# Attention scores and row maxima in three shared PSUM units, with the causal mask of the maxima made by an identity product

### What is the reference?

```python
Q = (x @ WQ + bQ)...; K = ...; V = ...          # [4, 16, 2048, 16]
scores = einsum('bhqd,bhkd->bhqk', Q, K) / sqrt(16)
scores = where(causal, scores, -100000.0)
A = softmax(scores, axis=-1)
Z = einsum('bhqk,bhkd->bhqd', A, V)
out = einsum('bhsd,de->bse', Z, WO) + 16 * bO
...
x = x + attn(xn, ...) + ffn(xn, ...)            # xn = layernorm(x)
```

### What does the change do?

Scores and maxima now share three PSUM units of two banks, taken in turn in TensorE's order of work; the turned maxima and z have a bank of their own. A score unit holds two heads, and one exponential reads both (up to 1,024 columns per partition instead of 512). A maxima job holds two heads as well, so that a reader takes up to 1,024 columns. Before, the reader of a row's last keys added a mask to its PSUM operand and reduced it in one instruction. Now the four diagonal tiles of a chunk form a job of their own: an identity product with a bf16 mask is written first (start) and the products are accumulated on it; all readers are plain reductions. The jobs are spread over the steps by count. The loop over groups is unrolled, with one list that gives the order of all engines, and VectorE, GpSimd and SyncE begin the attention stage after the projections' stores have landed. The arithmetic of the three bf16 parts is the same.

```diff
-                nc.gpsimd.memset(const["mask"][:], 0.0).then_inc(const_ready, 1)
+                nc.gpsimd.memset(const["mask32"][:], 0.0).then_inc(const_ready, 1)
...
-                nc.gpsimd.affine_select(out=const["mask"][:, 2 * CH - P:], in_=const["mask"][:, 2 * CH - P:], compare_op=ALU.is_ge,
-                                        fill=NEG, base=0, pattern=[[-1, P]], channel_multiplier=1).then_inc(const_ready, 1)
+                nc.gpsimd.affine_select(out=const["mask32"][:], in_=const["mask32"][:], compare_op=ALU.is_ge,
+                                        fill=NEG, base=0, pattern=[[0, TT], [-1, P]], channel_multiplier=1).then_inc(const_ready, 1)
                 nc.gpsimd.memset(vp[:, :, :, :, DH:DH + 1], 1.0).then_inc(const_ready, 1)
+                pool.wait_ge(const_ready, 7)
+                nc.gpsimd.tensor_copy(const["ident16"][:], ident[:]).then_inc(const["masks_set"], 1)
+                nc.gpsimd.tensor_copy(const["mask16"][:], const["mask32"][:]).then_inc(const["masks_set"], 1)
...
-RING = 2
-MW = 2 * CH
-SLOTS = 2
...
+UNITS = 3
 CUT = TT * (CB - 1)
 SETS = [(0, CUT), (CUT, KT)]
-def maximum_at(h, t):
-    t0, t1 = SETS[t >= CUT]
-    return GH * t0 + (t1 - t0) * h + t - t0
-NA = sum(pieces[0][1] < CUT for pieces in MAXIMA)
-LEAD = 12
+DIAGONAL, REST, SLOTS = 3, 4, 5
+def maxima(c):
+    for p in range(PAIRS):
+        yield ("diagonal", c, p, 0, 0)
+        yield ("odd", c, p, 0, 0)
+        if c == 0:
+            yield ("even", c, p, 0, 2)
+        if c > 1:
+            yield ("even", c, p, 0, 1)
+        for i in range(TT):
+            for k in range(c):
+                yield ("whole", c, p, i, k)
+FIRST_SET = [job for c in range(CB - 1) for job in maxima(c)]
+SECOND_SET = list(maxima(CB - 1))
+LEAD = 8
...
+def side_jobs(n):
 
     jobs = [[] for _ in range(NS)]
-    if has_prev:
-        jobs[Z_LAG].append(("z", CB - 1, True))
+    if n > 0:
+        jobs[Z_LAG].append(("z", n - 1, CB - 1))
     for c in range(CB - 1):
-        jobs[FIRST[c + 1] + Z_LAG].append(("z", c, False))
+        jobs[FIRST[c + 1] + Z_LAG].append(("z", n, c))
+    first = [("max", n + 1, job) for job in FIRST_SET]
+    second = [("max", n + 1, job) for job in SECOND_SET[:LEAD]]
+    cycle = [("max", n, job) for job in SECOND_SET[LEAD if n > 0 else 0:]] + [("negate", n, 1)]
+    cycle += first[:TURN_LAG] + [("turn", n, 1)] + first[TURN_LAG:] + [("negate", n + 1, 0)]
+    cycle += second[:TURN_LAG] + [("turn", n + 1, 0)] + second[TURN_LAG:]
...
+    passed, given = 0, 0
     for s, w in enumerate(room):
         passed += w
-        while given < len(cycle) and (spent + cost[given] / 2) * sum(room) <= passed * sum(cost):
-            if has_next or not cycle[given][2]:
+        while given < len(cycle) and (given + 0.5) * sum(room) <= passed * len(cycle):
+            if cycle[given][1] < QUADS:
                 jobs[s].append(cycle[given])
...
+def tensor_order():
+    order = [("max", 0, job) for job in FIRST_SET] + [("negate", 0, 0), ("turn", 0, 0)]
+    for n in range(QUADS):
+        for s, jobs in enumerate(side_jobs(n)):
+            if n or s:
+                value = [("value", n, s - 1) if s else ("value", n - 1, NS - 1)]
+            else:
+                value = []
+            order += [("score", n, s, 0)] + jobs[0::3] + [("score", n, s, 1)] + jobs[1::3] + value + jobs[2::3]
+    return order + [("value", QUADS - 1, NS - 1), ("z", QUADS - 1, CB - 1)]
+ORDER = tensor_order()
+def numbered(*kinds):
+    return {job: k for k, job in enumerate(job for job in ORDER if job[0] in kinds)}
+IN_UNITS = numbered("score", "max")
+SCORE = numbered("score")
+MAXIMUM = numbered("max")
+TURN_OR_Z = numbered("turn", "z")
+UNIT_JOBS = list(IN_UNITS)
...
-        sc = [ctx.enter_context(nc.psum_tensor(f"sc{k}", [P, CH], F32)) for k in range(3)]
-        ring = [ctx.enter_context(nc.psum_tensor(f"ring{k}", [P, MW], F32)) for k in range(RING)]
+        unit = [ctx.enter_context(nc.psum_tensor(f"unit{k}", [P, 2, CH], F32)) for k in range(UNITS)]
         pv = ctx.enter_context(nc.psum_tensor("pv", [P, CH], F32))
+        turned = ctx.enter_context(nc.psum_tensor("turned", [P, CH], F32))
...
-        def groups(eng, group):
-            group(0, 0, 0, False, True)
-            looped = (QUADS - 2) // 3
-            with eng.Fori(0, looped) as i:
-                group(3 * i + 1, i, 1, True, True)
-                group(3 * i + 2, i, 2, True, True)
-                group(3 * i + 3, i + 1, 0, True, True)
-            for n in range(3 * looped + 1, QUADS):
-                group(n, n // 3, n % 3, True, n + 1 < QUADS)
...
+        def projected(eng):
+            for per_chunk, sems in zip((1, 1, 4, QB), stored):
+                for u in range(2):
+                    eng.wait_ge(sems[u], 16 * per_chunk * NCH // 2)
...
-                        for h in range(GH):
-                            act.wait_ge(sc_ready, GH * (NS * n + s) + h + 1)
-                            if h == 0 and (has_prev or s >= 2):
+                        for p in range(PAIRS):
+                            act.wait_ge(sc_ready, SCORE["score", n, s, p] + 1)
+                            if p == 0 and NS * n + s >= 2:
                                 act.wait_ge(pv_done, NS * n + s - 1)
-                            nc.scalar.activation(pr[h // 2][s % 2][:, h % 2, q0:], sc[bank(u, s, h)][:, q0:], ACT.Exp).then_inc(exp_done, 1)
+                            k = IN_UNITS["score", n, s, p] % UNITS
+                            nc.scalar.activation(pr[p][s % 2][:, :, q0:], unit[k][:, :, q0:], ACT.Exp).then_inc(exp_done, 1)
...
+                def free_unit(job):
+                    k = IN_UNITS[job]
+                    if k >= UNITS:
+                        before = UNIT_JOBS[k - UNITS]
+                        if before[0] == "score":
+                            pe.wait_ge(exp_done, SCORE[before] + 1)
+                        else:
+                            pe.wait_ge(max_done, MAXIMUM[before] + 1)
+                    return unit[k % UNITS]
+                def score(n, s, p):
+                    u = n % 3
                     c, j = STEPS[s]
                     q0 = CH - width(c, j)
-                    if s > 0 or h > 2 or not (isinstance(n, int) and n == 0):
-                        pe.wait_ge(exp_done, GH * (NS * n + s) + h - 2)
-                    pe.matmul(sc[bank(u, s, h)][:, q0:], ks[u][:, h, j * P:(j + 1) * P], qs[u][:, h, c * CH + q0:(c + 1) * CH],
-                              start=True, stop=True).then_inc(sc_ready, 1)
-                def values(n, r, u, s):
+                    if s == 0 and p == 0:
+                        pe.wait_ge(m_landed, 16 * (2 * n + 1))
+                    if s == FIRST[CB - 1] and p == 0:
+                        pe.wait_ge(m_landed, 16 * (2 * n + 2))
+                    to = free_unit(("score", n, s, p))
+                    for e in range(2):
+                        h = 2 * p + e
+                        ins = pe.matmul(to[:, e, q0:], ks[u][:, h, j * P:(j + 1) * P], qs[u][:, h, c * CH + q0:(c + 1) * CH],
+                                        start=True, stop=True)
+                    ins.then_inc(sc_ready, 1)
+                def products(to, n, e, p, t, k0, keys, **group):
+                    h = 2 * p + e
+                    return pe.matmul(to, qs[n % 3][0:KROWS, h, t * P:(t + 1) * P], ks[n % 3][0:KROWS, h, k0 * P:k0 * P + keys], **group)
+                def maximum(n, job):
+                    kind, c, p, i, k = job
+                    if job == FIRST_SET[0]:
+                        pe.wait_ge(qk_loaded[n % 3], QKD * (n // 3 + 1))
+                    to = free_unit(("max", n, job))
+                    if kind == "diagonal":
+                        for e in range(2):
+                            pe.matmul(to[:, e, :], const["ident16"][:], const["mask16"][:].rearrange("p t k -> p (t k)"), start=True, stop=False)
+                        for t in range(TT):
+                            for e in range(2):
+                                ins = products(to[:, e, t * P:(t + 1) * P], n, e, p, TT * c + t, TT * c + t, P, start=False, stop=t == TT - 1)
+                    if kind == "odd":
+                        for e in range(2):
+                            products(to[:, e, 0:3 * P], n, e, p, TT * c + 3, TT * c, 3 * P, start=True, stop=True)
+                        for e in range(2):
+                            ins = products(to[:, e, 3 * P:], n, e, p, TT * c + 1, TT * c, P, start=True, stop=True)
+                    if kind == "even":
+                        for d in range(k):
+                            for e in range(2):
+                                ins = products(to[:, e, 2 * P * d:2 * P * (d + 1)], n, e, p, TT * (c + d) + 2, TT * (c + d), 2 * P, start=True, stop=True)
+                    if kind == "whole":
+                        for e in range(2):
+                            ins = products(to[:, e, :], n, e, p, TT * c + i, TT * k, CH, start=True, stop=True)
```

(174 more changed lines are left out.)

181 lines of the change are left out of this document (45 added, 136 removed).

### What does the profiler show before the change?

How to read it: one execution, slowest core, us unless ns; L and a number is a source line. 1 busy time by engine, 2 the same in 40 slices (tenths; PEclk the granted TensorE clock), 3 DMA queues, 4 the chain that set the end, 5 groups by cost and what they waited for, 6 DMA issues and landing times. The chain is left out here.

```text
span 2582.1 us, 45077 instructions
## 1 busy us (share of the span) xinstructions
PE 2427.4 (94%) x13088; PEld 982.8 (38%) x13088; DVE 1676.8 (65%) x3382; ACT 1400.1 (54%) x2950; POOL 423.0 (16%) x836
## 2 busy tenths in 40 slices
PE   7995599999999999999999999999999899999999
PEld 4552133333333333333333333333333255656566
DVE  5775588888878888788888788888887011111111
ACT  4441066676766766666676676767767721111110
POOL 5550411010111101011110111101111140303000
PEclk9996599999999999999999999999999999999999
DMA  6999902240413405043140422404000121222210
GB/s 213 295 292 222 140 22 35 44 72 7 73 26 54 71 6 74 10 68 50 30 74 5 73 29 51 72 6 73 6 8 9 43 93 66 82 65 65 65 65 32
DMA packets 135325, 179.78 MB, mean 70 GB/s; under 512 B 14450, under 2 KB 115204, under 8 KB 133060
## 3 DMA queue, kind: packets, MB, share of 16 engines
q1 hardware_dynamic: 132356, 171.91, 31.0%
q0 software_dynamic: 1248, 4.28, 0.5%
q10 hardware_dynamic: 1504, 0.92, 0.1%
HBM read 108.77 MB, written 68.16 MB: 69 GB/s over the span
## 5 line engine op out<-in xcount | busy, mean ns | idle before, releaser
L710 ACT ACTIVATE pr<-sc 128x512 f32<-128x512 f32 (+3 forms) x2560 | 1175.2, 538 | 606.5 <-PE sc L750 602.5
L822 DVE CUSTOM_DVE_ANT_0 ring<-ring,mask 128x640 f32<-128x640 f32 (+7 forms) x1024 | 901.4, 908 | 143.9 <-PE ring L732 129.0
L732 PE MATMUL ring<-ks,qs 96*128 96x512 bf16 (+3 forms) x2752 | 722.9, 347 | 62.5 <-DVE mx L822 25.6
L750 PE MATMUL sc<-qs,ks 99*128 99x512 bf16 (+3 forms) x2560 | 735.2, 354 | 31.3 <-ACT pr L710 13.3
L766 PE MATMUL pv<-pr,vq 128*32 128x512 f32 (+3 forms) x5120 | 604.7, 545 | 14.0 <-POOL pr L683 14.0
L820 DVE TENSOR_REDUCE mx<-ring 128x1 f32<-128x896 f32 (+4 forms) x512 | 489.2, 956 | 122.5 <-PE ring L732 114.6
L683 POOL TENSOR_SCALAR_AFFINE_SELECT pr<-pr 128x256 f32<-128x256 f32 x512 | 209.0, 408 | 1525.2 <-ACT pr L710 1520.3
L750 PEld LDWEIGHTS sc<-qs,ks 99*128 99x128 bf16 x2560 | 212.6, 98 | 586.1 <-ACT pr L710 436.5
L732 PEld LDWEIGHTS ring<-ks,qs 96*128 96x128 bf16 x2752 | 224.4, 99 | 465.3 <-DVE mx L822 185.0
L1031 DVE TENSOR_TENSOR y<-ps_y,x_res 128x256 f32<-128x256 f32 x64 | 27.2, 425 | 440.7 <-PE ps_y L986 440.7
L948 ACT ACTIVATE g<-ps_h,b1c 128x512 f32<-128x512 f32 x128 | 88.0, 687 | 391.4 <-PE ps_h L965 391.4
(11 more groups left out here) (64 smaller groups left out, 857.3 us busy)
## 6 DMA issues: line engine op xcount, KB each, us to landing
qk_scr<-parts SPq DMA_DIRECT2D x64, 384.0 KB, 4.8
qs<-qk_scr SPq DMA_DIRECT2D x96, 256.0 KB, 8.8
ks<-qk_scr SPq DMA_DIRECT2D x96, 256.0 KB, 19.1
v_scr<-vp SPq DMA_DIRECT2D x64, 256.0 KB, 4.6
vq<-v_scr SPq DMA_DIRECT2D x16, 1024.0 KB, 25.5
x_in<-in_x SPq DMA_DIRECT2D x16, 512.0 KB, 4.9
xnT_scr<-xnT SPq DMA_DIRECT2D x16, 512.0 KB, 2.8
zn_scr<-zn SPq DMA_DIRECT2D x64, 128.0 KB, 1.8
```

The source lines that it names most:

```text
L710: nc.scalar.activation(pr[h // 2][s % 2][:, h % 2, q0:], sc[bank(u, s, h)][:, q0:], ACT.Exp).then_inc(exp_done, 1)
L732: ins = pe.matmul(pair[:, at + k1:at + k1 + w], qs[of][0:KROWS, h, t * P:(t + 1) * P], ks[of][0:KROWS, h, k0 + k1:k0 + k1 + w], start=True ...
L750: pe.matmul(sc[bank(u, s, h)][:, q0:], ks[u][:, h, j * P:(j + 1) * P], qs[u][:, h, c * CH + q0:(c + 1) * CH], start=True, stop=True).then_ ...
L822: ins = nc.vector.tensor_tensor_reduce(out=piece, in0=piece, in1=mask[:, MW - keys:MW], scale=1.0, scalar=NEG, op0=ALU.add, op1=ALU.max, a ...
```

### How long did it take before?

| | us |
|---|---|
| time, median of 3 runs | 2579.87 |
| lowest and highest run | 2579.51, 2581.54 |
| the profiled execution, span | 2582.1 |
| TensorE (PE) busy | 2427.4 (94%) |
| VectorE (DVE) busy | 1676.8 (65%) |
| ScalarE (ACT) busy | 1400.1 (54%) |
| GpSimd (POOL) busy | 423.0 (16%) |
| from 1000 to 1500 us: PE, DVE, ACT, POOL busy | 482.9, 411.4, 339.4, 57.6 |

### Did it help?

New time over old: 1.0459, so slower.

| | us |
|---|---|
| before, median of 4 runs beside these | 2579.69 |
| after, median of 4 runs (lowest, highest) | 2698.27 (2697.51, 2698.72) |
| ratio after to before, 95% interval | 1.0459 (1.0445 to 1.0474) |
| the profiled executions, spans | 2582.1 before, 2695.7 after |

What follows compares the result with a forecast made beforehand. TensorE's fixed order of work in attention, busy 483 of every 500 us, was taken as the bound. 16 x (3.6 + 2 + 2 - 1) = 106 us, less 16, gave 90 us slower, shaded to 80: 2,660 us, between 2,570 and 2,740.

Steps and rivals of the forecast that it cites:

- The main cause: Attention, shared units: a step's second maxima job waits 0.35 us for its unit in some 28 steps, 10 us per group.
- the layout: Scores and maxima sharing three units: new wait against old, net 2 us more per group; turns and z leaving, 1 us less.
- the unrolling: Loop over groups: the longest issue stall of 4.3 us goes, about 4 us in each of four passes, 16 us less.
- the identity products: Diagonal maxima jobs on TensorE: eight per group, each with a pair of 512-wide products of 0.45 us, adding 3.6 us per group.
- The step of the prediction that failed: Score order on TensorE: the new 10 us wait replaces the fourth score's 0.32 us wait, about 0.2 us in 40 steps, 8 us.
- The short products: Maxima on TensorE: 80 products of 128 columns per group where there were about 26, estimated to add 2 us per group.
- The strongest way to the other side: Fewer, wider readers on ScalarE and VectorE remove TensorE's small waits, 3 us or more per group; about 2,515 us; faster 0.27.

### Why was the prediction right, and which of its terms were not?

The prediction was about 80 us slower, 2,660 us in a range of 2,570 to 2,740; measured were 118.6 us slower, 2698.3 us. The direction and the mechanism were right: TensorE's order of work is fixed, it was given more products, and it now waits for shared PSUM units. The sizes of the terms were not. The main cause was put at a small part of what it costs, and that the sum came as near as it did is in part luck: set against its sum of 90 us before shading, the layout was off by +108, the unrolling by -33, the start by +24, the identity products by -15 and the rest of the maxima, by difference, by about -55 us, which leaves +29.

**The main cause: scores and maxima share three PSUM units, and one exponential of up to 1,024 columns reads a whole unit.** With the old PSUM layout (three single banks for the scores, two units of two banks for the maxima and what is turned) and the scores' old 512-wide readers put back alone, and all else as changed, the kernel took 2574.6 us instead of 2698.3 us, 124 us less, and a group of four heads took 106.8 instead of 115.9 us. In the new order the second maxima job of a step needs the unit of the step's first score pair. In the step shown, that unit is taken at 1184.78 us, filled in 0.44 us, read by the exponential from 1185.42 for about 0.97 us, and used by the job at 1186.50 us, 1.72 us after it was taken. With the second head's exponential left out, so that ScalarE holds a full unit for 0.60 instead of 1.02 us in the mean, and TensorE's work the same, the changed kernel took 2596.3 us, 102 us less. The prediction had this wait at 10 us a group (it put the job's start at 1.65 us, though its own terms 0.43 + 0.2 + 0.95 add up to 1.58). That was about right: the 9.1 us that a group gained with the old layout and the 1.9 us or so that the old layout had been paying for the exponential itself (next paragraph) are 11 us.

**The step of the prediction that failed** is the one that set this wait against an old one. It said that the wait replaces one of 0.32 us before the fourth score, of which 0.2 us in each of 40 steps cost TensorE 8 us a group, and that turning the maxima and z outside the ring gives 1 us back. So only 1 us a group, 16 us in all, would be left for the new layout. It measured 124 us. The 0.32 us was a wait of the weight load, not of the products. The products of the same step lost 0.10 us (timeline of the kernel before):

```profile
1184.79 0.70 PE L750 MATMUL sc<-qs,ks 99*128 99x512 bf16 x2
1185.10 0.10 PEld L750 LDWEIGHTS sc<-qs,ks 99*128 99x128 bf16 x1 [0.32 <-ACT pr L710]
...
1185.33 0.49 PE L732 MATMUL ring<-ks,qs 96*128 96x512 bf16 x2
```

The third and the fourth score advance TensorE by 1185.33 - 1184.79 = 0.54 us, where an undisturbed pair of 512 columns takes 0.44 us (1184.02 to 1184.46). The fourth score's load, at 1185.10 us, is made while TensorE is at work on the pair, so most of such a wait is lead that is given up, not time. Halving the exponential's columns in the kernel before, with its groups written out, won 35 us, 105.5 to 103.6 us or 1.9 us a group, and after it the products waited only 1.3 us for the exponential; halving the exponential in the changed kernel won 6.6 us a group. So the old wait cost some 2 us a group, not 8.

A halved exponential does not take back all that the layout costs, since the shared units are also held by VectorE, for 1.2 us a time. TensorE's idle time put down to VectorE's reads of the maxima is 46 us in the changed kernel, 53 us with the exponential halved, and 9 us with the old layout and readers of the scores. The Trainium skill, in "Perfetto Trace Analysis", section "Optimization Strategy", says that the same gap repeating on the engine that should be saturated can mean that there isn't enough on-chip memory for the next tile. By that rule the trace agrees: there are 243 gaps of about 0.26 us, 63.5 us in all, before the same line.

**The identity products** were put at 3.6 us a group, 58 us. Without them the kernel took 2655.3 us, 43 us less (3.0 us a group). A pair advances TensorE by 0.44 us in the trace, as the prediction took it. That some of them stood where TensorE would have waited anyway is likely, but the waits of the run without them are only 2.5 us longer behind the exponential, so it isn't shown. The Trainium skill, in "TensorE: Matmul & The Clock Gate", section "Wait — 56ns, not 53.3ns?", gives 215.7 ns from start to start for 512 columns at 2.4 GHz. For a pair that makes 0.43 us, an estimate from the skill's figure, and the trace's 0.44 us agrees.

**The short products** were estimated at 2 us a group. No run isolates them. With the old layout and readers of the scores put back, all other parts of the new maxima together (identity products, short products, larger pieces, plain reductions) cost 106.8 - 105.5 = 1.3 us a group over the kernel before with its groups written out. If the identity products cost the same 3.0 us there, the other parts are a gain of about 1.7 us a group, by difference. That the larger and fewer pieces are what gains is argued, not shown.

**The unrolling** was put at 16 us, from the longest issue stall alone. Unrolling the kernel before, and nothing else, took it from 2581.0 to 2531.8 us, 49 us. Two things were missed. After each of the three edges the granted clock is at 0.5 for some 9 us, which makes an edge 7.1 us. And a group inside the loop took 107.9 us where the same group in straight code took 105.5 us.

**The start** was not in the prediction at all. The change has TensorE wait for the rows of ones before the first maxima, which do not read them. With the wait in front of the first score instead, the kernel took 2674.4 us, 24 us less. The first negation came 36 us later after the change, but only 24 us of that counted, since GpSimd's preparation of weights was the next to be waited for.

The account, each part by a run of its own: layout and readers of the scores +124, identity products +43, late start +24, unrolling -49, together +142 us. Measured are +118.6 us. The remaining -23 us fit the 1.7 us a group that the other changes of the maxima gain by difference. The first three were measured by taking a part out of the changed kernel and the last by putting it into the kernel before, so the sum holds only as far as the parts don't depend on each other.

**The strongest way to the other side**, that fewer and wider readers would take TensorE's small waits away, was wrong for the scores. The exponential of 1,024 columns lowers ScalarE's busy time by 67 us (1400.1 to 1332.8), and with the old layout, where 65 us of them are back, the kernel is 124 us faster, so they were not on the path, while the wide exponential returns both banks at once and late. How much of the 124 us is the sharing and how much the width of the exponential stays open: the run put back both. That VectorE's reads cost 46 us of idle time with shared units and 9 us without says that the sharing has a part of its own. Three shared units with two exponentials of 512 columns were not tried.

### What carries over to other kernels?

When two streams of one engine share a ring of PSUM units, each can end up waiting for the other's reader, even if both readers have time to spare (after the change ScalarE was busy for 49% and VectorE for 61% of the span). Count from the moment when a unit is taken to the moment when it is free (1.72 us here), and compare that with the time that the writer takes to come round (three pairs of 0.43 us, 1.29 us). A wider reader gives its banks back later; here its saving of 67 us was on an engine that was not on the path. An old wait may be set against a new one only at what the products lost by it, not at what the weight load waited. Before a change with several parts is judged, take the parts apart: here one of them, unrolling, was worth 49 us and was buried under the others, and with the old PSUM layout and the scores' old readers all the rest of the change was a gain of 0.2% over the kernel before.

### What did the runs show of the hardware that was not expected?

A hardware loop cost more than its edges. At the edge shown TensorE idled 2.8 us (a weight load waited 3.7 us), and the granted clock then stood at 0.5 for some 9 us, though the engine had been busy at full clock before; and between the edges a group took 2.3% longer than the same code unrolled (107.9 against 105.5 us), as it did against the kernel's own last groups outside the loop (105.7 us).

A weight load's wait is a poor measure of lost time. In the kernel before with its groups written out, the scores' loads waited 420.5 us for the exponential over the whole span, and TensorE's products 12.9 us; halving the exponential's work won 35 us, which lies between the two and near the lower one. In the changed kernel the products' idle time behind the exponential was 73.6 us, and halving it won 102 us. With the old layout put back the scores' loads waited longer, 519.2 us, and the kernel was 124 us faster.
